# The first three steps of a fused AdaLN block written out by hand, with the second sequence's n1 on VectorE

### Which function is being tuned?

```python
# 16 sequences of 256 tokens, 128 channels; 16 heads of 8
mod = (silu(c) @ wmod).reshape(16, 6, 1, -1)
sa, ca, ga, sb, cb, gb = (mod[:, i] for i in range(6))
ga = (2 * (ga >= 0) - 1) * maximum(abs(ga), 0.25)        # gb likewise
h = layernorm(x) * (1 + ca) + sa
# linear attention, then a feed-forward of 4 x 128 hidden channels
Q, K, V = elu(h @ Wq + bq) + 1, elu(h @ Wk + bk) + 1, h @ Wv + bv
att = (Q @ KV per head) / (Q @ sum(K) + eps)
y  = layernorm(h + att @ Wo + bo) * g1 + beta1
z  = layernorm(y + relu(y @ W1 + b1) @ W2 + b2) * g2 + beta2
x  = x + ga * z
# time-mixing channel block
h2 = layernorm(x) * (1 + cb) + sb;  h2_prev = h2 shifted by one token
xr, xk = mu_r * h2 + (1 - mu_r) * h2_prev, mu_k * h2 + (1 - mu_k) * h2_prev
x  = x + gb * sigmoid(xr @ W_r.T) * (relu(xk @ W_k.T) ** 2 @ W_v.T)
```

### Which lines change?

The code of steps 0, 1 and 2 is taken out of the loop on ScalarE and TensorE and written out. VectorE now makes the statistics and n1 of sequence 1 (ScalarE did n1). K of sequence 1 stands ahead of the attention product of sequence 0 on TensorE. The gate chunks (2, 5) of the modulation are made ahead of (4, 3), each copied on its own, and GpSimd begins the gates before the scale of sequence 2. One keep-warm product goes. From step 3 on, VectorE's, ScalarE's and TensorE's order stays as it was. The core of the diff:

```diff
 # ScalarE
-            def raw_columns():
-                act.wait_ge(cols_mm, 2)
-                nc.scalar.activation(raw_mod[:, :], banks[1][:, 0:4 * S], ACT.Copy).then_inc(raw_ok, 1)
+            def raw_columns(i):
+                act.wait_ge(cols_mm, 2 + i)
+                part = slice((2 - 2 * i) * S, (4 - 2 * i) * S)
+                nc.scalar.activation(raw_mod[:, part], banks[1][:, part], ACT.Copy).then_inc(raw_ok, 1)
+            def first_steps():
+                h_turned(0)
+                k_exponent(0)
+                act.wait_ge(bq_ok, 1)
+                q_exponent(0)
+                q_relu()
+                state_out(0)
+
+                h_turned(1)
+                raw_columns(0)
+                act.wait_ge(bv_mm, 1)
+                nc.scalar.activation(bv_rows[:, :], banks[6][0:S, 2 * D:3 * D], ACT.Copy).then_inc(bv_ok, 1)
+                k_exponent(1)
+                q_exponent(1)
+                raw_columns(1)
+                q_relu()
+                attention_turned(0)
+                state_out(1)
+                take_n1(2)
+                weights_of(2)
+                act.wait_ge(gates_turned, 1)
...
+                h_turned(2)
+                k_exponent(2)
+                q_exponent(2)
+                x1_turned(0)
+                q_relu()
+                attention_turned(1)
+                state_out(2)
+                act.wait_ge(b1_ok, 1)
+                for f in range(FF):
+                    hidden_out(0, f)
+                take_n1(3)
+                weights_of(3)
 # GpSimd
             def step(t):
+                if t == 1:
+                    gate_parts()
                 if live(t + 1):
                     first_scale(sa + 1)
 # VectorE
             nc.vector.tensor_scalar(modT[:, ROW, :], modT[:, SAMCA, :], 1.0 / 128, None, ALU.mult).then_inc(cols_ok, 1)
+            dve.wait_ge(x_in[1], 16)
+            norm_stats("n1", x_chunk(1))
+            dve.wait_ge(mean_ok, 1)
+            norm_mv("n1", 2)
             bias_part(1)
+
+            def second_n1(c):
+                if c == 0:
+                    dve.wait_ge(shift_n1_ok, 2)
+                return nc.vector.tensor_scalar(n1[1][:, c, :], x_all[:, NC + c, :], rstd["n1"][:, c:c + 1],
+                                               shift_n1[:, c:c + 1], ALU.mult, ALU.add)
...
+                if t == 0:
+                    second_n1(0)
...
                     nc.vector.scalar_tensor_tensor(k_sb[:, :, :], exp_k[:, :, :], 1.0, chunked(banks[4]), ALU.min,
                                                    ALU.max).then_inc(k_ok, 1)
                 if t == 0:
+                    second_n1(1).then_inc(n1_ok, 1)
                     direct_weights(0)
...
-                if t == 1:
-                    y_stats()
-                    norm_mv("ny", 1)
...
-                if live(t - 1) and not y_first and t != 1:
+                if live(t - 1) and not y_first:
                     y_stats()
...
                     nc.vector.tensor_tensor(kvs[:, :], banks[3][:, 0:D + H], mask[:, :], ALU.mult).then_inc(kvs_ok, 1)
+                if t == 1:
+                    norm_mv("ny", 1)
                 if live(t - 1) and not y_first:
                     normalise("ny", ny, lambda c: y[:, c, :], sb_ + 1, ny_ok)
 # TensorE
+            def first_steps():
+                pe.wait_ge(const_pool, 4)
+                n1_transposes(0)
+                direct_row(0)
+                direct_row(1)
...
+                k_product(0)
+                q_product(0)
+                bv_product()
+                state_product(0)
+                n1_transposes(1)
+                second_modulation((2, 5), 2)
+                value_of_state(0)
+
+                k_product(1)
+                attention_product(0)
+                q_product(1)
+                pe.wait_ge(raw_ok, 1)
+                second_modulation((4, 3), 0)
+                pe.wait_ge(w12_loaded, 16)
+                pe.wait_ge(bv_ok, 1)
+                hidden_bias(0, 2)
+                attention_transposes(0)
+                state_product(1)
+                output_product(0)
+                value_of_state(1)
+                turn_gates()
+
+                n1_transposes(2)
+                attention_product(1)
+                hidden_bias(2, FF)
+                k_product(2)
+                q_product(2)
+                attention_transposes(1)
+                ny_transposes(0)
+                state_product(2)
+                need(pe, x1T_ok, 1)
+                hidden_product(0, 0)
+                hidden_product(0, 1).then_inc(w1a_mm, 1)
+                pe.wait_ge(b1_ok, 1)
+                hidden_product(0, 2)
+                hidden_product(0, 3).then_inc(w1b_mm, 1)
+                output_product(1)
+                value_of_state(2)
+                need(pe, hidb_ok, 1)
+                for c in range(NC):
+                    residual_into(banks[6], x1T, c)
+                feed_forward_out(0, FF).then_inc(z_mm, 1)
```

More of the change, by code:

```diff
@@ L304, in keep, with h_turned, x1_turned @@
                                      bias=mod_col(SB, s)).then_inc((keep_ok, keepk_ok)[i], 1)
+            def h_turned(s):
+                need(act, y_mm, s - 1)
+                need(act, hT_mm, s + 1)
+                nc.scalar.activation(hT[s % 2][:, :], banks[0][:, 0:L], ACT.Identity, scale=mod_col(CA, s),
+                                     bias=mod_col(SHIFT, s)).then_inc(hT_ok, 1)
+            def x1_turned(s):
+                need(act, x1T_mm, s + 1)
+                nc.scalar.activation(x1T[:, :], banks[7][:, 0:L], ACT.Identity, scale=cols[:, G1:G1 + 1],
+                                     bias=beta1_b2[:, :]).then_inc(x1T_ok, 1)
@@ new lines, in k_exponent, with q_exponent, q_relu @@
+            def k_exponent(s):
+                need(act, k_mm, s + 1)
+                nc.scalar.activation(exp_k[:, :, :], chunked(banks[4]), ACT.Exp, bias=neg1[:, :]).then_inc(expk_ok, 1)
+            def q_exponent(s):
+                need(act, q_ok, s)
+                need(act, q_mm, s + 1)
+                nc.scalar.activation(exp_q[:, :], banks[5][:, 0:L], ACT.Exp, bias=bq_col[:, :])
+            def q_relu():
+                nc.scalar.activation(relu_q[:, :], banks[5][:, 0:L], ACT.Relu, bias=bq_col[:, :]).then_inc(expq_ok, 1)
@@ new lines, in hidden_out, with state_out @@
+            def hidden_out(s, f):
+                if f % 2 == 0:
+                    need(act, (w1a_mm, w1b_mm)[f // 2], s + 1)
+                bank = hidden_bank(s + 2) if f >= 2 else banks[7]
+                last = nc.scalar.activation(hid[:, f, :], bank[:, f % 2 * L:(f % 2 + 1) * L], ACT.Relu, bias=b1_cols[:, f:f + 1])
+                if f % 2:
+                    last.then_inc((hida_ok, hidb_ok)[f // 2], 1)
+            def state_out(s):
+                need(act, aks_mm, s + 1)
+                nc.scalar.activation(a_sb[:, :], banks[3][:, 0:D], ACT.Copy).then_inc(a_ok, 1)
@@ new lines, in weights_of @@
+            def weights_of(s):
+                act.wait_ge(wvo_loaded, 16)
+                need(act, wvp_ok, s - 1 - DIRECT)
+                nc.scalar.activation(wv_mod[s % 2][:, :], wv, ACT.Copy, scale=mod_col(CA, s)).then_inc(wvm_ok, 1)
+            def first_steps():
[18 more added lines that the diff above has]
+                act.wait_ge(gates_turned, 1)
+                nc.scalar.activation(mod_rows[:, :, :], banks[2][0:S, D:4 * D].rearrange("p (k d) -> p k d", k=3),
+                                     ACT.Copy).then_inc(rows_ok, 1)
+                h_turned(2)
[10 more added lines that the diff above has]
+                weights_of(3)
@@ L306, in step @@
             def step(t):
                 sa, sb_, sd, sc = t, t - 1, t - 2, t - 4
+                if t < 3:
+                    if t == 0:
+                        first_steps()
+                    return
                 if live(t):
[L309 to L312, removed]
@@ L313, in step @@
-                if t == 1:
[L314 to L318, removed]
+                    h_turned(sa)
+                x1_turned(sd)
                 if live(t - 4):
@@ L327, in step @@
                 if live(t):
[L328 to L352, removed]
-                if live(t):
-                    need(act, aks_mm, sa + 1)
-                    nc.scalar.activation(a_sb[:, :], banks[3][:, 0:D], ACT.Copy).then_inc(a_ok, 1)
@@ L356, in step @@
[L356 to L359, removed]
+                    k_exponent(sa)
+                    q_exponent(sa)
+                    q_relu()
+                hidden_out(sd, 0)
+                attention_turned(sb_)
+                for f in range(1, FF):
+                    hidden_out(sd, f)
@@ L360, in step @@
+                if live(t):
+                    state_out(sa)
+                if live(t + 1):
+                    weights_of(t + 1)
                 if live(t - 4):
@@ L369, in step @@
                     take_n1(t + 1)
[L370 to L376, removed]
             steps(step)
```

(189 more changed lines are left out.)

### Where does the old version spend its time?

The page is one execution under the profiler, slowest core; times in us unless marked ns, Lnnn a source line. Parts: engine busy times, 40 slices in busy tenths (PEclk is TensorE's granted clock), DMA queues, the critical chain, the costliest instruction groups (busy, mean ns, idle before and its releaser), DMA issues. The chain is left out here.

```text
span 163.4 us, 4085 instructions
## 1 busy us (share of the span) xinstructions
PE 156.6 (96%) x1159; PEld 145.5 (89%) x1159; DVE 128.2 (78%) x580; ACT 118.7 (73%) x324; POOL 105.6 (65%) x243
## 2 busy tenths in 40 slices
PE   7998999999999999999999999999999999999990
PEld 7886888999999999999999999999999999788780
DVE  3754887898888979797979888888979787878931
ACT  4365895779696969596978879696969694845570
POOL 4326568586676767777776767676767748664540
PEclk9999999999999999999999999999999999999998
DMA  4896349800010101010100001010101010100112
GB/s 129 259 288 181 108 173 401 333 0 0 0 38 0 32 0 36 0 36 0 36 2 16 20 2 32 0 36 0 34 0 38 0 32 0 29 10 5 29 32 68
DMA packets 8190, 9.95 MB, mean 61 GB/s; under 512 B 708, under 2 KB 6376, under 8 KB 8168
## 3 DMA queue, kind: packets, MB, share of 16 engines
q1 hardware_dynamic: 7872, 9.60, 18.2%
q10 hardware_dynamic: 296, 0.08, 0.2%
HBM read 7.55 MB, written 2.13 MB: 59 GB/s over the span
## 5 line engine op out<-in xcount | busy, mean ns | idle before, releaser
L1016 PE MATMUL bank<-w,hid 128*128 128x128 f32 x240 | 31.5, 275 | 0.0
L1079 PE MATMUL bank<-x1T,w 128*128 128x256 f32 x120 | 30.9, 380 | 0.0
L1016 PEld LDWEIGHTS bank<-w,hid 128*128 128x128 f32 x240 | 29.3, 192 | 0.0
L475 POOL TENSOR_TENSOR rstd_n<-vare_n,power 128x2 f32<-128x2 f32 x30 | 23.7, 791 | 2.3
L311 ACT ACTIVATE hT<-bank,modT 128x256 f32<-128x256 f32 x16 | 9.0, 564 | 21.2 <-PE bank L1005 21.2
L1079 PEld LDWEIGHTS bank<-x1T,w 128*128 128x128 f32 x120 | 21.5, 190 | 2.5 <-ACT x1T L317 0.2
L471 POOL TENSOR_TENSOR vare_n<-mv_n,eps 128x2 f32<-128x2 f32 x30 | 5.8, 195 | 19.9 <-DVE mv_n L615 19.9
L281 ACT ACTIVATE n<-x_all,shift_n,rstd_n 128x128 f32<-128x128 f32 x32 | 13.9, 486 | 2.6 <-POOL shift_n L483 2.6
L621 DVE TENSOR_SCALAR ny<-bank,mv_ny,rstd_ny 128x128 f32<-128x128 f32 x32 | 11.7, 405 | 3.3 <-POOL rstd_ny L475 1.9
L350 ACT ACTIVATE hid<-bank,b_cols 128x256 f32<-128x256 f32 x30 | 13.2, 521 | 0.0
L621 DVE TENSOR_SCALAR n<-x,mv_n,rstd_n 128x128 f32<-128x128 f32 x28 | 8.4, 343 | 6.0 <-POOL rstd_n L475 6.0
(11 more groups left out here) (187 smaller groups left out, 469.3 us busy)
## 6 DMA issues: line engine op xcount, KB each, us to landing
gm_rows<-mod_rows_dram SPq DMA_DIRECT2D x2, 960.0 KB, 9.2
out<-out_sb SPq DMA_DIRECT2D x15, 128.0 KB, 1.8
gm_rows<-mod_rows_dram SPq DMA_DIRECT2D x1, 768.0 KB, 6.2
w<-in_w SPq DMA_DIRECT2D x1, 512.0 KB, 6.1
bv_row<-bv_rows_dram SPq DMA_DIRECT2D x1, 512.0 KB, 4.5
bv_row<-bv_rows_dram SPq DMA_DIRECT2D x1, 384.0 KB, 3.1
gm_rows<-mod_rows_dram SPq DMA_DIRECT2D x1, 384.0 KB, 3.6
x_all<-in_x SPq DMA_DIRECT2D x2, 128.0 KB, 2.5
```

The source lines that it names most:

```text
L475: nc.gpsimd.tensor_tensor(rstd[name][:, :], vare[name][:, :], power[:, :], ALU.pow).then_inc(rstd_ok[name], 1)
L1016: last = nc.tensor.matmul(banks[6][:, c * D:(c + 1) * D], hid[:, f, c * 128:(c + 1) * 128], w2[:, f, :], start=False, stop=(f == FF - 1 an ...
L1079: return nc.tensor.matmul(bank[:, f % 2 * L:(f % 2 + 1) * L], w1[:, f * 128:(f + 1) * 128], x1T[:, :], start=True, stop=True)
```

### What were the times without the change?

| | before |
|---|---|
| time, median of 2 runs | 165.16 us (164.0 to 166.31) |
| profiled execution, its own time | 165.1 us |
| its span | 163.4 us |
| TensorE busy | 156.6 us (96%) |
| VectorE busy | 128.2 us (78%) |
| ScalarE busy | 118.7 us (73%) |
| GpSimd busy | 105.6 us (65%) |

### What was expected?

TensorE was taken to bound the kernel. An early start gaining 1.1 us, against hidden products 2.0 us later with 1.0 us of work already done, put step 3 1.0 us later, roughly halved to +0.6: 165.8 us, range 164.2 to 167.2.

### Did it help?

Change in run time: +0.84%.

The changed kernel is slower, by less than 2%: the ratio to the kernel before is 1.0084, 95% interval 1.0058 to 1.011, that is +1.4 us of 164.31 us. The medians of all executions are 166.43 us (43 runs, 164.69 to 169.41) against 164.31 us (42 runs, 163.59 to 166.36). The times of both kernels fall into groups some 2 us apart, of which the ratio leaves out the slowest and mixes the others; in the lowest group alone the medians are 165.0 us (16 runs, up to 165.3) after and 164.0 us (28 runs, up to 164.9) before, 1.0 us apart.

A forecast was written before the change was run, and what follows sets the result against it.

The forecast's parts named there:

- TensorE bounds the steady steps: Steady steps: TensorE busy 9.00 of 9.00 us, so only TensorE reaching step 3 earlier keeps a gain; lost time stays lost.
- The early n1 of sequence 1 gains 1.1 us: First steps: n1 on VectorE precedes the first a_sb; transposes of n1 of sequence 2 start near 16.55 us, not 17.63.
- TensorE then stalls 1.5 us for att: Step 2: K and Q end near 19.0 us, att of sequence 1 near 20.5, its transposes ahead of ny's: about 1.5 us.
- Hidden products 2.0 us later, with 1.0 us of work already done: Step 2: hidden products start near 21.9 us, transposes and state product already behind them; step 3 starts 1.0 us later.
- Halved to 0.6 us for the uncertainty of the chain: Net loss at step 3: the 1.0 us delay, roughly halved for uncertainty of the chain, gives +0.6 us.
- The time itself: Whole kernel: 165.8 us predicted, range 164.2 to 167.2; chance 0.95 of staying within 2%.
- Faster if att and y hide behind K and Q, then 164.1 us: Step 2: if VectorE's chain of y and att comes early enough, the whole 1.1 us gain holds; no separate chance given.
- the prize of 1.1 us: First steps: the gain from early n1, kept whole if y and att hide behind K and Q, giving 164.1 us.

### Why the direction was right and the size was not

The forecast was slower by 0.6 us, 165.8 us in all; measured were 0.84%, which is 1.4 us. In the traces, from the first state product to VectorE's last result, the change cost 0.99 us. The rest of the 1.4 probably comes from starts about 2 us late, which seem to be about half of the executions that the ratio counts for the changed kernel, and one in seven of those for the kernel before. The main cause of the outcome is the new order of step 2 on TensorE (with ScalarE's to match): the transposes of attention 1 stand ahead of those of y and of every hidden product. That order alone, put into the kernel before, made it 0.97% slower (0.51 to 1.43%), and with only that order put back the changed kernel was level with the one before, 1.0011 (0.9953 to 1.007). TensorE's order and ScalarE's were moved together, so their shares aren't separated; the idle time on TensorE ended with attention 1 from VectorE.

- **TensorE bounds the steady steps, so a loss in the first steps is never made up.** Right. From step 3 to VectorE's last result six kernels took 134.10 to 134.39 us.
- **The early n1 of sequence 1 gains 1.1 us.** Right in kind and too small: the transposes of n1 of sequence 2 started at 16.06 us, not the 16.55 that was forecast, against 17.63 before. That lead of 1.57 us is worth nothing in this order: without it, in the kernel before with only the new order, step 3 started at 26.67 us, with it at 26.70.
- **TensorE then stalls 1.5 us for att.** Right; 1.86 us were measured, from the end of Q at 18.55 us to 20.41. Att itself came at 20.35 (forecast 20.5), y at 18.02 (forecast 18.2). The Trainium skill says in "TensorE: Matmul & The Clock Gate", "Step-by-step: what each phase is for", that matmuls stay in program order and only weight loads are pulled ahead. The trace agrees: y was ready 1.66 us before TensorE resumed, and no transpose of it went past the waiting one.
- **Hidden products 2.0 us later, with 1.0 us of work already done: step 3 starts 1.0 us later.** Near: 26.70 us against 25.44, a loss of 1.26. The hidden products started 1.83 us later, and the work done ahead of them was worth 0.57 us, not 1.0: from their start to step 3 it took 4.98 us, before 5.55. In the kernel before, the transposes of attention 1 took TensorE 0.22 us and the state product 0.44 us.
- **Halved to 0.6 us for the uncertainty of the chain.** This step failed. The times of the chain came within 0.5 us of what was measured, and their errors were not all on the loss's side: the lead came out 0.5 us too small, K and Q too late, and the stall too short, which cancelled, since att, not TensorE, sets when the stall ends. Doubt of a chain widens the range; it does not move the likeliest value toward zero. Without the halving the sum was 1.0 us, against 1.26 at step 3, 0.99 at VectorE's last result and 1.4 by the ratio; that it meets the 0.99 so closely is in part luck, as its two terms were both too large.
- **The time itself.** 165.8 us was reckoned from a median of two runs, 165.16 us, one at 164.0 and one at 166.31. Over 42 runs the kernel before takes 164.31 us, so about 0.85 us of the forecast time came from the starting point. By the ratio, which needs no starting point, the forecast was 0.4% up where 0.84% was measured.
- **Faster if att and y hide behind K and Q, then 164.1 us.** The chain of att did not hide in the changed kernel. With att moved into VectorE's wait of 1.10 us ahead of y it did, and y missed by only 0.20 us; yet the kernel came level, 0.9983 (0.9937 to 1.0029), and not 1.1 us faster. The state product then waited 0.61 us for k_sb, and that wait stands in no term of the forecast. No kernel here hid both fully, so the prize of 1.1 us is untested; the nearest came to none of it.

Where the expected gain of the change went can be said as well. It pulled TensorE's own work forward by 1.57 us, but not the chain that the hidden products need: y's statistics began at 15.69 us against 15.80 before, and y was normalised at 18.02 against 17.84. The aggregation of y (its mean and variance) now stands behind kvs, the masked attention state; with only these two swapped, y was normalised 0.39 us sooner after state product 0. With attention 1 back behind the hidden products, TensorE waited 0.89 us for y and for x1T, the scaled transpose of y, and spent 0.36 us on products for the hidden layer's bias that the change had moved there. Of a lead of 1.7 us, 0.13 us was left at the first hidden product.

### What carries over to other kernels?

When an in-order engine is the bottleneck, write the time at which each operand becomes ready beside the place at which the stream asks for it, and put the earliest ready first: here y was ready at 18.75 us and att at 20.35, and asking for att first cost 1.2 us at the start of the next step. Filling an engine's idle slots early is worth only as much as the chain that ends the next wait moves with it; look for that chain before counting the lead as gain.

### What did the runs show of the hardware that was not expected?

**The first matmuls run at two speeds from one execution to the next.** In two of six profiled executions TensorE's eight keep-warm passes ahead of the transposes of n1 of sequence 0 took 2.05 and 2.06 us, in the others 1.14. The two were of the changed kernel with attention 1 moved into VectorE's wait, and of the changed kernel with the aggregation of y ahead of kvs. The timeline of the latter, and after it that of the changed kernel; TensorE's instructions are the same:

```profile
6.43 2.05 PE L1010 MATMUL bank<-warm 128*128 128x128 f32 x8
8.27 0.64 PE L1068 MATMUL bank<-ident,n 128*128 128x128 f32 x2
```

```profile
5.34 1.14 PE L1010 MATMUL bank<-warm 128*128 128x128 f32 x8
```

All six executions began slowly: their first fourteen passes took 3.2 to 3.4 us, 0.23 to 0.24 us each. In the changed kernel a pass took about 0.11 us from 5.3 us on, in the two late ones only from 9.5 to 10 us on. That is a factor of two, as between TensorE's two clock levels (1.2 and 2.4 GHz), though the granted clock in the rows of these stretches reads 1.00. Against the changed kernel it cost 2.17 us by state product 0 with the aggregation ahead of kvs and 1.95 us with attention 1 in the wait, more than anything that the change does. The latter execution took 165.66 us, where seven of the nine others of that kernel took 163.62 to 163.99, so the late start is probably what sets the groups of times some 2 us apart. Whether the clock was in fact at its lower level is argued from that factor and not shown.

**The last store of 64 KB takes 1.6 us or about twice that.** The slower of the two last stores landed in 1.6 us in four of the six profiled executions, in 3.0 us in the kernel before with only the new order, and in 3.6 us in the kernel before itself. The two effects together are larger than the difference under study, which is why the marks inside the trace were read and not the spans.
